# A fused Perceiver block on one core: new engine orders, local values evicted by VectorE, and one more sparsemax row for VectorE

**Profiler page.** One profiled execution on the slowest core, in us unless ns is written; L12 is line 12 of the kernel. 1 busy time (PEld: TensorE's weight loads), 2 busy tenths in 40 slices (PEclk: granted clock), 3 DMA queues, 4 the chain that ended last, 5 costly groups with the idle time before them and its releaser, 6 DMA issues.

```text
span 575.4 us, 13879 instructions
## 1 busy us (share of the span) xinstructions
PE 485.2 (84%) x4732; PEld 381.8 (66%) x4732; DVE 351.9 (61%) x1449; ACT 344.4 (60%) x1097; POOL 175.5 (31%) x285
## 2 busy tenths in 40 slices
PE   8647888799879879869887966879999997999995
PEld 4424564576566467457556645658888996999994
DVE  2588778768768958876877898974246431111111
ACT  1478698789788968977977896764234310111110
POOL 4412511602602432251260252623123531222222
PEclk9875899989889889898988966779999998999999
DMA  9200360100010010029920000230489541693221
GB/s 294 60 6 1 131 219 1 48 12 1 2 47 10 2 48 12 0 57 320 307 59 2 10 1 2 86 97 10 158 283 322 140 110 40 183 310 57 38 38 20
DMA packets 38216, 50.99 MB, mean 89 GB/s; under 512 B 3936, under 2 KB 31840, under 8 KB 38144
## 3 DMA queue, kind: packets, MB, share of 16 engines
q1 hardware_dynamic: 20560, 21.38, 12.8%
q10 hardware_dynamic: 12800, 19.60, 10.1%
q0 software_dynamic: 4784, 9.12, 6.8%
HBM read 34.35 MB, written 15.74 MB: 87 GB/s over the span
## 4 chain that ended last, share of the span: by engine, by line
PE 44%; ACT 18%; DVE 16%; POOL 12%; issue 6%; DMA 1%; POOLq 0%; SPq 0%; DVEq 0%; ACTq 0%
ACT junk L745 13%; PE bank L1271 8%; PE bank L1281 7%; PE bank L585 4%; POOL guess L1005 4%; PE bank L566 4%; PE bank L1425 4%; DVE st_scores L881 3%; ACT scores L680 3%; PE bank L517 2%; PE bank L536 2%; DVE junk L897 2%; POOL a L1041 2%; PE bank L1436 2%; PE bank L551 2%
## 5 line engine op out<-in xcount | busy, mean ns | idle before, releaser
L745 ACT ACTIVATE junk<-scores,u_it 128x256 bf16<-128x256 f32 x415 | 204.8, 499 | 29.3 <-POOL u_it L1009 14.8
L897 DVE SCALAR_TENSOR_TENSOR junk<-scores,u_it,blank 128x256 bf16<-128x256 f32 x225 | 98.5, 491 | 0.0
L745 ACT ACTIVATION_READ_ACCUMULATOR junk<-scores,u_it 128x1 f32 x415 | 79.3, 191 | 0.0
L1287 ACT ACTIVATE scores<-bank 128x512 f32<-128x512 f32 x24 | 14.3, 597 | 78.3 <-PE bank L1271 78.3
L1055 PE MATMUL bank<-wk,ident 128*128 128x512 f32 x60 | 41.2, 816 | 9.6 <-ACT scores L680 9.6
L881 DVE BATCH_NORM_STATS2 st_scores<-scores 128x6 f32<-128x256 f32 x128 | 43.2, 410 | 9.2 <-ACT scores L680 9.2
L1036 POOL TENSOR_TENSOR e<-a,mx 128x1024 f32<-128x1024 f32 x8 | 15.2, 1900 | 92.1 <-DVE mx L853 92.1
L1323 POOL DMA_INDIRECT out<-xn,token x12 | 18.6, 1552 | 74.8 <-DVE xn L1316 74.8
L435 POOL TENSOR_SCALAR ve<-mv 128x1 f32<-128x1 f32 x24 | 4.9, 204 | 118.9 <-DVE mv L429 118.2
L566 PE MATMUL bank<-aT,vz 128*32 128x64 f32 x1024 | 36.1, 224 | 3.0 <-DVE aT L821 2.6
L536 PE MATMUL bank<-q_bd,kT 32*128 32x128 f32 x512 | 24.3, 340 | 16.6 <-ACT aT L688 13.2
(11 more groups left out here) (195 smaller groups left out, 1035.1 us busy)
## 6 DMA issues: line engine op xcount, KB each, us to landing
lists<-blank SPq DMA_DIRECT2D x1, 9540.0 KB, 36.6
ctxT<-in_ctxT SPq DMA_DIRECT2D x8, 512.0 KB, 4.3
wup<-in_upT ACTq DMA_DIRECT2D x4, 1024.0 KB, 5.1
wdn<-in_downT ACTq DMA_DIRECT2D x4, 1024.0 KB, 8.6
wup<-in_upT POOLq DMA_DIRECT2D x2, 1024.0 KB, 9.1
wdn<-in_downT POOLq DMA_DIRECT2D x2, 1024.0 KB, 12.2
scores<-in_upT ACTq DMA_DIRECT2D x2, 1024.0 KB, 5.5
scores<-in_downT ACTq DMA_DIRECT2D x2, 1024.0 KB, 8.4
```

The lines of the kernel that those rows point to most:

```text
L745: last = act.activation(junk[:, b, j, :], s_sb[i][:, b, j, :], ACT.Relu, bias=u_it[:, it, b, j:j + 1], accum_out=f_it[:, it, b, j:j + 1])
L897: last = dve.scalar_tensor_tensor(out=junk[:, b, j, :], in0=s_sb[i][:, b, j, :], scalar=u_it[:, it, b, j:j + 1], in1=zeros, op0=ALU.add, o ...
```

**Old kernel.**

| | before |
|---|---|
| time, median of 3 runs | 572.0 us (569.64 to 575.1) |
| the profiled execution: its time, its span | 577.32 us, 575.4 us |
| granted PE clock, mean | 0.912 |
| busy PE / PEld | 485.2 us (84%) / 381.8 us (66%) |
| busy DVE | 351.9 us (61%) |
| busy ACT | 344.4 us (60%) |
| busy POOL | 175.5 us (31%) |
| chain that ended last, by engine | PE 44%, ACT 18%, DVE 16%, POOL 12%, issue 6% |

**Computes.**

```python
x = x + xattn(layernorm(x), ctx, ctx)     # 16 heads over 256 keys, sparsemax(scores)
x = x + local(layernorm(x))               # qkv; k and v times W_lat; 7-wide windows, softmax
x = x + moe(layernorm(x))                 # router softmax, top 2 of 8 experts, gelu, dff 1024

def sparsemax(x):      # the kernel finds tau with sum(relu(x - tau)) = 1
    ...
    return jnp.clip(x - tau, 0.0)
```

**Patch.** All lists of steps (head, pass, drain) are written anew. The lists of one pass are shown whole; those of head and drain hold the same kinds of steps for their tiles and are left out. In a pass, PE now takes the cross attention's second score step (scores1), and the local attention's score product (windows), at the head of the next pass, the local keys' and values' product (latent) ahead of scores1, and the local projection in two steps (qkv0 for queries and keys, qkv1 for values) with the router's transpose between them. The filler ahead of scores3 goes, and one ahead of norm comes. The local values are evicted with their bias by one DVE instruction instead of two of ACT. In the third evaluation DVE takes six rows of sixteen instead of five in the tiles 1 to 6. On DVE, sum2 (the softmax's sums), the second half of the score statistics (start1a, start1b) and the first values' eviction (v0) stand at other places.

```diff
@@ -50,20 +50,23 @@
     return list(zip(ends, ends[1:]))
 
 
-def dve_rows(t):
+MORE_ROWS = (2,)
+
+
+def dve_rows(t, it):
 
     if t == 0:
         return [range(0, 4), range(8, 10), range(10, 12)]
-    return [range(*x) for x in thirds(0, ROWS.get(t, COMMON))]
-
-
-def act_rows(t):
+    return [range(*x) for x in thirds(0, ROWS.get(t, COMMON + (it in MORE_ROWS)))]
+
+
+def act_rows(t, it):
 
     if t == 0:
         return [range(4, 8), range(12, 14), range(14, 16)]
-    if ROWS.get(t, COMMON) == 5:
+    if ROWS.get(t, COMMON + (it in MORE_ROWS)) == 5:
         return [range(5, 8), range(8, 12), range(12, 16)]
-    return [range(*x) for x in thirds(ROWS[t], BT * NJ)]
+    return [range(*x) for x in thirds(ROWS.get(t, COMMON + (it in MORE_ROWS)), BT * NJ)]
...
 ORDER = {
     "PE": """
-        F:scores2+ F:warm_scores3+ F:scores3+ F:stats C:logits+ B:warm_flag1 B:warm_flag2 B:warm_flag3 C:turn2 F:v0+
-        C:attend2a C:attend2b B:flag B:again0 F:v1+ B:tau B:weights0 F:norm B:again1 B:weights1 F:queries B:attend C:proj
-        B:out F:keys0 F:keys1 B:norm2 C:router B:qkv F:scores0 F:scores1 B:latent B:warm_windows B:windows""",
+        F:scores1+ B:warm_windows+ B:windows+ C:logits+ F:scores2+ F:scores3+ F:stats B:warm_flag1 F:v0+ B:warm_flag2
+        C:turn2 B:warm_flag3 C:attend2a C:attend2b B:flag F:v1+ B:again0 B:tau B:weights0 F:warm_norm F:norm B:again1
+        B:weights1 F:queries C:proj B:attend B:out F:keys0 F:keys1 B:norm2 B:qkv0 C:router B:qkv1 F:scores0 B:latent""",
     "ACT": """
-        M:sums40+ M:sums41+ M:sums42+ C:turn2 C:attend2 M:sums00 M:sums01 M:sums02 F:stats B:weights0 F:norm M:sums10
-        B:weights1 M:sums11 M:sums12 B:attend M:sums20 M:sums21 M:sums22 B:norm2 F:keys0 F:keys1 C:router M:sums30 B:qkv
-        B:latent F:scores0 F:scores1 M:sums31 M:sums32 F:scores2 F:scores3 B:exp2""",
+        B:exp2+ M:sums40+ M:sums41+ M:sums42+ C:turn2 C:attend2 M:sums00 M:sums01 M:sums02 B:weights0 F:stats F:norm
+        M:sums10 B:weights1 M:sums11 M:sums12 B:attend M:sums20 M:sums21 M:sums22 B:norm2 F:keys0 F:keys1 C:router M:sums30
+        B:latent F:scores0 M:sums31 M:sums32 F:scores1 F:scores2 F:scores3""",
     "DVE": """
-        F:v0+ F:stats B:check B:tau M:sums00 F:norm B:weights0 M:sums01 M:sums02 M:update0 F:v1+ B:weights1 M:sums10
-        M:sums11 M:sums12 F:queries M:update1 C:proj B:out M:sums20 C:norm3 B:norm2 M:sums21 M:sums22 M:update2 B:qkv
-        M:sums30 M:sums31 B:latent M:sums32 B:windows F:start0a F:start0b M:update3 B:sum2 C:logits F:start1a F:start1b
-        M:sums40 M:sums41 M:sums42 M:update4 M:general""",
+        F:stats B:check B:tau F:norm M:sums00 B:weights0 M:sums01 M:sums02 M:update0 F:v1+ B:weights1 M:sums10 M:sums11
+        M:sums12 F:queries C:proj M:update1 C:norm3 B:out M:sums20 M:sums21 B:norm2 M:sums22 M:update2 B:qkv0 B:qkv1
+        M:sums30 M:sums31 B:latent F:start0a B:windows M:sums32 C:logits F:start0b M:update3 M:sums40 M:sums41 B:sum2
+        M:sums42 F:start1a F:start1b F:v0 M:update4 M:general""",
     "POOL": """
-        C:router+ F:start0+ F:start1+ F:stats C:logits+ C:proj B:out F:xb B:windows B:sum2""",
+        F:start0+ F:start1+ F:stats C:logits+ C:proj C:router B:out B:windows B:sum2 F:xb""",
 }
...
-    "norm2": {"x2T": 6}, "qkv": {"qk": 7, "v": 4}, "latent": {"kl": 5, "vl": 6},
+    "norm2": {"x2T": 6}, "qkv0": {"qk": 7}, "qkv1": {"v": 4}, "latent": {"kl": 5, "vl": 6},
...
-WARM = {"warm_scores3": ("s7", 1), "warm_flag1": ("fl", 1), "warm_flag2": ("fl", 1), "warm_flag3": ("fl", 1),
+WARM = {"warm_flag1": ("fl", 1), "warm_flag2": ("fl", 1), "warm_flag3": ("fl", 1),
         "warm_windows": ("l0", 1), "warm_norm": ("xnT", 1)}
...
-            if step == "qkv":
+            if step in ("qkv0", "qkv1"):
+                f, first, count = ("qk", 0, 2 * KC) if step == "qkv0" else ("v", 2 * KC, KC)
                 pe.wait_ge(*read_out("x2T", t))
-                for f, first, count in (("qk", 0, 2 * KC), ("v", 2 * KC, KC)):
-                    wait_free(pe, f, t)
-                    for n in range(count):
-                        for kk in range(KC):
-                            last = mm(ps(f)[:, n * P:(n + 1) * P], wqkv[:, kk, (first + n) * P:(first + n + 1) * P],
-                                      xn2T[:, kk, :], start=(kk == 0), stop=(kk == KC - 1))
-                    last.then_inc(*filled(f))
+                wait_free(pe, f, t)
+                for n in range(count):
+                    for kk in range(KC):
+                        last = mm(ps(f)[:, n * P:(n + 1) * P], wqkv[:, kk, (first + n) * P:(first + n + 1) * P],
+                                  xn2T[:, kk, :], start=(kk == 0), stop=(kk == KC - 1))
+                last.then_inc(*filled(f))
...
-            if step == "qkv":
-                act.wait_ge(*full("v", t))
-                if after_first(t):
-                    act.wait_ge(*full("vl", t - 1))
-                for c in range(KC):
-                    last = act.activation(v2T[:, c, :], ps("v")[:, c * P:(c + 1) * P], ACT.Identity,
-                                          bias=bqkv[:, 2 * KC + c:2 * KC + c + 1])
-                last.then_inc(*emptied("v"))
...
-            if step == "qkv":
+            if step == "qkv1":
+                dve.wait_ge(*full("v", t))
+                if after_first(t):
+                    dve.wait_ge(*full("vl", t - 1))
+                dve.tensor_tensor(v2T[:, :, :], ps("v")[:, 0:KC * P].rearrange("p (c n) -> p c n", c=KC),
+                                  bqkv[:, 2 * KC:3 * KC].unsqueeze(2).to_broadcast([P, KC, P]), op=ALU.add).then_inc(*emptied("v"))
+            if step == "qkv0":
...
-            for m in act_rows(t)[half]:
+            for m in act_rows(t, it)[half]:
...
-            for m in dve_rows(t)[half]:
+            for m in dve_rows(t, it)[half]:
```

More of the change, by code:

```diff
@@ L77 @@
     "PE": """
-        F:stats:0 F:norm:0 F:queries:0 F:keys0:0 F:keys1:0 F:scores0:0 F:scores1:0 F:scores2:0 F:scores3:0 F:stats:1 F:v0:0
-        F:v1:0 F:norm:1 F:queries:1 F:keys0:1 F:keys1:1 F:scores0:1 F:scores1:1""",
+        F:stats:0 F:norm:0 F:queries:0 F:keys0:0 F:keys1:0 F:scores0:0 F:scores1:0 F:scores2:0 F:scores3:0 F:v0:0 F:v1:0
+        F:stats:1 F:norm:1 F:queries:1 F:keys0:1 F:keys1:1 F:scores0:1""",
     "ACT": """
-        F:stats:0 F:norm:0 F:keys0:0 F:keys1:0 F:scores0:0 F:scores1:0 F:scores2:0 F:scores3:0 M:sums00:0 M:sums01:0
-        M:sums02:0 F:stats:1 F:norm:1 M:sums10:0 M:sums11:0 M:sums12:0 M:sums20:0 M:sums21:0 M:sums22:0 F:keys0:1 F:keys1:1
-        M:sums30:0 F:scores0:1 F:scores1:1 M:sums31:0 M:sums32:0 F:scores2:1 F:scores3:1""",
+        F:stats:0 F:norm:0 F:keys0:0 F:keys1:0 F:scores0:0 F:scores1:0 F:scores2:0 F:scores3:0 F:stats:1 M:sums00:0
+        M:sums01:0 M:sums02:0 M:sums10:0 F:norm:1 M:sums11:0 M:sums12:0 M:sums20:0 F:keys0:1 M:sums21:0 M:sums22:0
+        F:keys1:1 F:scores0:1 F:scores1:1 M:sums30:0 F:scores2:1 M:sums31:0 M:sums32:0 F:scores3:1""",
     "DVE": """
[L85 to L88, removed]
+        F:stats:0 F:norm:0 F:queries:0 F:start0a:0 F:start0b:0 F:start1a:0 F:start1b:0 M:sums00:0 F:stats:1 M:sums01:0
+        M:sums02:0 M:update0:0 F:v0:0 F:v1:0 F:norm:1 M:sums10:0 M:sums11:0 M:sums12:0 M:update1:0 M:sums20:0 M:sums21:0
+        M:sums22:0 F:queries:1 M:update2:0 M:sums30:0 M:sums31:0 F:start0a:1 F:start0b:1 F:start1a:1 M:sums32:0 M:update3:0
+        M:sums40:0 M:sums41:0 M:sums42:0 M:update4:0 M:general:0 F:start1b:1 F:v0:1""",
     "POOL": """
-        F:stats:0 F:xb:0 F:start0:0 F:start1:0 F:stats:1 F:xb:1""",
+        F:stats:0 F:xb:0 F:start0:0 F:start1:0 F:xb:1 F:stats:1""",
 }
@@ L115 @@
     "PE": """
[L116 to L125, removed]
@@ L126 @@
-        E:up1:7 E:up2:7 E:up3:7 E:down0:7 E:down1:7 E:down2:7 E:down3:7""",
-    "ACT": """
[L128 to L134, removed]
@@ L135 @@
-    "DVE": """
[L136 to L143, removed]
+        F:scores1:7 F:scores2:7 B:windows:5 C:logits:4 F:scores3:7 F:v0:7 B:warm_flag2:6 F:v1:7 C:turn2:5 C:attend2a:5
@@ new lines @@
+        B:warm_flag1:6 B:flag:6 C:attend2b:5 B:again0:6 B:tau:6 B:weights0:6 B:again1:6 B:weights1:6 R:rank:0 B:attend:6
+        C:proj:5 B:out:6 B:norm2:6 C:router:5 B:qkv0:6 B:qkv1:6 B:latent:6 E:turn:0 C:logits:5 E:up0:0 E:turn:1 B:windows:6
+        E:up1:0 B:flag:7 E:up2:0 E:up3:0 E:down0:0 B:again0:7 E:down1:0 E:down2:0 B:tau:7 B:weights0:7 E:turn:2 E:down3:0
+        E:up0:1 E:up1:1 C:turn2:6 E:up2:1 B:again1:7 B:weights1:7 E:up3:1 C:attend2a:6 C:attend2b:6 B:attend:7 C:proj:6
+        B:out:7 E:up0:2 E:down0:1 E:down1:1 E:down2:1 B:norm2:7 E:down3:1 B:qkv0:7 B:qkv1:7 C:router:6 E:up1:2 B:latent:7
@@ new lines @@
+        C:logits:6 E:up2:2 E:up3:2 B:windows:7 E:down0:2 E:turn:3 E:down1:2 E:down2:2 E:down3:2 E:up0:3 E:up1:3 E:up2:3
+        E:up3:3 E:down0:3 E:down1:3 C:turn2:7 E:down2:3 R:rank:1 C:attend2a:7 C:attend2b:7 E:down3:3 E:turn:4 C:proj:7
```

(31 more changed lines are left out.)

**Outcome.** New time over old: 1.0302, so slower.

| | before | after |
|---|---|---|
| time, median | 570.9 us (569.64 to 575.1, 4 runs) | 588.54 us (587.46 to 591.11, 4 runs) |
| ratio, 95% interval | | 1.0302 (1.0235 to 1.0369) |
| the profiled execution: its time, its span | 577.32 us, 575.4 us | 587.46 us, 585.6 us |
| granted PE clock, mean | 0.912 | 0.91 |
| busy PE / DVE / ACT / POOL | 485.2 / 351.9 / 344.4 / 175.5 us | 488.8 / 356.2 / 338.2 / 174.0 us |

The kernel is 3.0% slower. The two traces differ by 10.2 us, less than the 17.6 us of the medians, since the profiled execution of before lay above its median and that of after was the fastest of its four; where the other 7 us lie no trace shows.

The account below looks back on a forecast made before the run. The prediction took a chain that changes engines (PE, ACT, DVE, GpSimd) to hold each pass; 0.75 us saved in each of six passes gives 4.5 us, so 572.0 - 4.5 = 567.5 us, range 560 to 577 us.

Parts of the forecast that it names:

- No engine is full, and a chain that changes engines holds a pass of 47.8 us: One pass: PE up to the local keys, ACT's evictions and evaluations, then DVE's statistics and GpSimd's starting point, 47.8 us.
- ScalarE loses 1.1 us of work a pass, VectorE takes 0.9 us: Each pass: the local values' eviction (0.63 us) and one evaluation row (about 0.48 us) leave ACT; DVE gains 0.9 us.
- about half of the savings shorten a pass, by 0.75 us: Each of six passes: about half of 1.65 us saved in different arms of the loop, 0.75 us, 4.5 us in all.
- The local keys come 0.55 us sooner, as half of 1.09 us moves behind the latent product: PE in a pass: one of two score steps (scores1) goes behind the latent product, so the keys come 0.55 us sooner.
- Nothing for head and drain: The rewritten head and drain, outside the passes: no gain or loss put in the sum.
- The strongest way to the other side: DVE's late sums, statistics and values' eviction delay GpSimd: 1.5 us more in six passes, 581 us; slower by over 1%: 0.18.

**Why the prediction was wrong.**

It forecast 567.5 us, and the kernel took 588.5 us, 3.0% more than before. **The main cause is where the new lists put the softmax sums (sum2) on VectorE: behind four rows of the last evaluation instead of ahead of them.** GpSimd's product with these sums waits for them, and GpSimd works strictly in order, so its two starting points, and ScalarE's next evaluations, come late too. In a traced pass the way from the eviction of the second norm to the second starting point grew from 27.0 to 29.4 us, while the rest of the pass kept 20.5 to 20.7 us, and five passes lost 10.9 us. The four rows make 1.6 of these 2.3 us. Put alone into the kernel before, the late sums with the late statistics cost 2.1% (585.7 us beside 574.5); the two were not run apart.

The other 0.7 us comes from further up: the windows product on TensorE is late, and with it VectorE's update ahead of the sums. Mostly this is the split of the two score steps on TensorE: put alone into the kernel before, it brought the exponentials 0.8 us later, of 1.2 with the whole change, and cost 0.8%. The moved eviction and row alone cost another 0.65%. With the sums, the statistics and the score steps put back in the changed kernel, four executions took 577.1 to 587.4 us; the two faster ones give a ratio of 1.010 (1.002 to 1.019) instead of 1.030, the median of all four 1.020.

- *No engine is full, and a chain that changes engines holds a pass of 47.8 us.* Right in the main: it is VectorE's and GpSimd's part of this chain that grew. But the chain was named as VectorE's statistics and GpSimd's starting point, and left out what stands between them: the softmax sums (1.14 us, from 241.97) and GpSimd's product with them (1.90 us, from 243.47).
- *ScalarE loses 1.1 us of work a pass, VectorE takes 0.9 us.* The sizes were right (the eviction took 0.415 us on VectorE, a row 0.5 us, and ScalarE's total fell by 6.2 us). **The first step that failed is the next one, that about half of the savings shorten a pass, by 0.75 us.** With this work moved alone, in the old orders, the mean pass stayed at 47.8 us and the kernel took 575.8 us beside 572.7. ScalarE has waits between its rows, and work taken out of it only made them longer, from 29.3 to 31.8 us in all.
- *The local keys come 0.55 us sooner, as half of 1.09 us moves behind the latent product.* Wrong in size and sign. The 16 products of both steps, over four row groups, took 1.10 us; the 8 of one step, over two row groups, took 1.07 us. So nothing was saved ahead of the keys: they were evicted 5.33 us behind the second norm, 5.15 before, as the router's transposes now stand ahead of them too. And TensorE had 1.0 us more to do ahead of the windows product.
- *Nothing for head and drain.* That was near enough: the five passes account for 10.9 of the 11.9 us by which the expert loop began later in the trace. But the forecast counted six such passes.
- *The strongest way to the other side: sums, statistics and values late on VectorE, 1.5 us in each of six passes, 581 us.* **Here is the second step that failed, and the larger: this mechanism was named, but the sum has no term for it.** It is what happened, as far as the sums go; a pass lost 2.2 us in the mean, as the split came on top, and slower had a chance of only 0.18. The chain of the kernel before could have decided it: GpSimd's product (1.90 us) and both its power steps (1.87 and 1.62 us) lay on it, so a delay of the sums could hardly be hidden.

Undoing one part in the changed kernel won little: the sums alone back gave a ratio of 1.034, the sums and statistics back 1.026, the score steps back 1.025, from 1.030. The traces show three things beside it. With the sums alone back, one VectorE row a pass took 2.12 us instead of 0.48, beside GpSimd's product. With the statistics back too, GpSimd's steps lay beside VectorE's rows and took longer, so of 1.6 us at the sums 0.85 us reached the starting point. And with the statistics back as well, or the score steps back, TensorE's stretch between the eviction of the weights and the attention took 0.5 to 0.8 us more in the mean, at a lower granted clock. What sets the clock level of a given pass stays open, and so does how much of this would hold in other executions, since each kernel has one trace; the two main traces differ by 10.2 us, the medians by 17.6. The evaluations at the pass's end, the queries and the projection that now stand ahead of the attention on TensorE, and GpSimd's later `xb` (0.73 us where a copy of 0.40 us stood) were not run apart.

**What to carry to other kernels.**

Work taken off an engine saves time only if that engine ends the wait: look for its idle time and who ends it, and count nothing where another engine's result does. When a list of steps is set anew, walk the chain of waits and check, on each in-order engine, what now stands ahead of every step on it; a short reduction that feeds another engine goes first, the filler rows behind. And look at what runs beside it: a step moved to the right place in its own list can land beside an instruction of the neighbour that it collides with.

**What the runs showed of the hardware.**

**A VectorE row with two inputs in SBUF waits for a GpSimd product.** A `scalar_tensor_tensor` with both tensors in SBUF took 2.12 us instead of 0.48 beside a GpSimd product of 1.99 us, in the two kernels where it came to stand there; eight statistics instructions, with one tensor each, took 2.70 us beside the same product as elsewhere. The Trainium skill, "SBUF — State Buffer", section "Who interferes with whom", states that a VectorE instruction with two SBUF inputs contends with a GpSimd instruction that reads SBUF, and one with a single SBUF input, outside the two-port modes, does not. By that rule the row waits for the product's end, and the trace agrees: the product ended at 253.76 and the row at 254.05.

**Eight products over two row groups take as long as sixteen over four.** The operands of these products are 32 rows high and lie at one of four places, called row groups here. 16 products over the four row groups took 1.10 us from the first to the next step's start, and 8 over two of them 1.07 us, both at a granted clock of 1.00. These are the PE timelines of the kernel before and after:

```profile
230.19 1.17 PE L517 MATMUL bank<-kT,q_bd 32*128 32x256 f32 x16
```

```profile
235.84 1.14 PE L529 MATMUL bank<-kT,q_bd 32*128 32x256 f32 x8
```

The Trainium skill, "TensorEngine Tiling (Array Packing)", section "Key Properties", says that different tiles can load and multiply in parallel. The trace agrees, a row group being such a tile: with half of the tiles in use the products came at half the rate.

**Time saved ahead of TensorE can be lost in its clock.** The same stretch of products took 5.50 us at a granted clock of 1.00 and 6.81 us at 0.75, in two passes of one kernel, each behind about 3 us without a product. Splitting the score steps in the kernel before made the way ahead 1.0 us longer, and in the one trace this stretch came out 1.0 us shorter, at 1.00 instead of 0.73. The other way round, the 16 transposes of the softmax's result took 1.91 us at 1.00 behind 1.1 us without a product, and 3.52 us at 0.53 where TensorE had waited 2.56 us for them, with the sums late in the kernel before.
